# The same operations and waits in another order on all engines of a convolution and matching-pursuit kernel

## The chip, the cores and the metric

One Trainium2 chip, one of its cores. The metric is the device time of one execution in microseconds; lower is better.

## What is computed

Sixteen images of 64 channels and 128 x 128 pixels go through two residual layers, each on a group-normalised copy of its input (32 groups, eps 1e-5). The first is a circular 3 x 3 convolution, written with FFTs in the reference. The second cuts the image into 4 x 4 patches of all channels (1024 numbers), codes each by orthogonal matching pursuit over 512 unit-norm atoms in five greedy steps, and puts the patches back together.

```python
h_bar = (D.T @ X).T
for k in range(1, 6):
    scores = abs(h * ~mask)
    index = argmax(scores, axis=1)
    mask[bidx, index] = True
    # row of a progressive Cholesky factor L from G[I, index]
    ...
    y = solve_triangular(L, h_bar[I]); x_stack = solve_triangular(L.T, y)
    h = h_bar - einsum('bk,bkn->bn', x_stack, G[I])
recon = D @ coeffs
...
x = x + conv(gn(x), weight)
x = x + omp(gn(x), dictionary)
```

## The kernel before

An image has 1024 patches, which are 8 tiles of 128 partitions; four tiles make a group g (0 or 1). One pursuit step k of one group of one image is a *unit*, and there are 160 of them. Three lists say in which order the units of several images are interleaved: HEAD (18 units), UNITS (10 units, used once for each of eleven periods) and TAIL (32 units). A period i holds, in order, n0 to n9, written (images back, g, k): n0 (1,0,0), n1 (2,1,3), n2 (1,0,1), n3 (2,1,4), n4 (1,0,2), n5 (1,1,0), n6 (1,0,3), n7 (1,1,1), n8 (1,0,4), n9 (1,1,2). So while two older images are in the pursuit, a newer one goes through convolution and correlation, and a still older one is reconstructed.

Each engine has its own instruction stream, written by a function `period(i)` for that engine, and runs it in order; semaphores join the engines. Where the work around the units stands is set by tables of numbers. Each engine's table is keyed by a place in the unit list.

- **VectorE.** A unit is `project` (u L1245, h L1254: subtracts the orthogonalised rows from h; none at k = 0) and `search` (maximum of each of four tiles L1105, its index L1114, then `which` L1117, `pos` L1119, `cell` L1123, `hsel` L1128). VECTOR_PLAN puts pieces between them, at key 16 n + s, s being the place in the unit: "al" are steps of the Cholesky algebra (L1153 to L1185, for k = 4 also L1221 and L1226), "ce" builds a one-hot coefficient tile (L1002, L1010), "pk" adds an atom to the patch sum of a group's last tile (L1023), "gn" makes normalisation factors and weights, among them the copy `shift` (L1070).
- **ScalarE.** Four scores per unit, absolute values of h into one of two score buffers (L969). SCALAR_PLAN adds, after score t of unit n at key 4 n + t: "st" statistics passes (L635), "ev" the eviction of a convolution round with its residual (L922), "z" the normalised patches of a tile, two instructions each, into one of two z buffers (L900), "h" the copy of a correlation result (L910), "ct" (L860) and "c0" (L869) for the coefficients, "ps" the first atom of a patch sum (L877), "re" a reconstruction copied to `rb` (L888).
- **GpSimd.** Only transfers. `find_cells` gathers 4 k single numbers per partition of the Gram matrix (L778), `find_rows` four rows of 512 numbers of it (L794), `fetch` an atom (L817, "get"), `add` an accumulating store of half a group's reconstruction to the output (L802). For a unit the cells come first, then its rows; ADD_PLAN puts gets and adds between a unit's cells and rows (key n) or behind its rows (key n + 0.5).
- **TensorE.** Written out as calls in `head`, `period` and `tail`: `correlate` (patches times dictionary, 16 matrix products a tile, L1335, "corr"), `convolve` (one of eight rounds, L1391 to L1400, "conv"), `turn` (transposes a coefficient tile, L1303), `recon` (L1321, L1323), `average` and `bias` (L1372, L1377). Correlations and reconstructions share three PSUM banks; BANKS says which takes which.

`bank_of` looks a bank up; the order on an engine is nothing but the loop over units and the table:

```python
between(-1)
for n, (back, g, k) in enumerate(order):
    if k > 0:
        find_cells(i - back, g, k)
    between(n)
    if k < KMAX - 1:
        find_rows(i - back, g, k)
    between(n + 0.5)
```

ScalarE's score waits for h of its tile and, from the third tile on, for the maximum of two tiles earlier:

```python
if t > 1:
    act.wait_ge(top_found[g], at(img, STEPS, k * T + t - 1))
act.activation(score[t % 2][:], h[:, g * T + t, 0:ATOMS], ACT.Abs).then_inc(score_ready[g], 1)
for b, what in plan.get(n * T + t, ()):
    extra(what, i - b)
```

Of the kernel before, what the change touches and what calls it, by code (L numbers as in the profile page):

```python
# [1752 lines left out]
```

## Time and profile before

| what | us |
|---|---|
| time, median of 3 runs | 3295.68 (3295.4 to 3302.02) |
| the profiled execution's own time | 3296.47 |
| its span | 3294.3 |
| head, up to the first search of the first period | 522.5 |
| eleven periods | 2085.6 |
| tail | 686.2 |

| engine | busy us of the span | share |
|---|---|---|
| TensorE matmul | 2872.8 | 87% |
| VectorE | 2594.3 | 79% |
| GpSimd | 2091.0 | 63% |
| ScalarE | 1786.3 | 54% |

The shares are means over the whole span. Because each engine runs in order and waits for others, a busy share says little about which engine ends a stretch; for that one looks at what an instruction waited for, which the profile gives in brackets as idle time and releaser. "issue" there means that the profile shows nothing that it waited for.

### The profile page before, as it was taken

To read this page: it belongs to the slowest core of one execution; us is meant where nothing else is said; L and a number is where in the kernel's file an instruction comes from. 1 tells how busy PE (TensorE), PEld (TensorE's weight loads), DVE (VectorE), ACT (ScalarE), POOL (GpSimd) and SP (SyncE) were. 2 spreads that over 40 slices of the span, in tenths; PEclk is the share of its full clock that TensorE was granted. 3 is DMA by queue.
4 is the path that set the end of the run, shared out by engine and by line. 5 is a ranking of instruction groups with operands and counts; after the bars stand their busy time and mean duration, and the time that the engine had idled before them with its cause. 6 is when DMAs were issued, how large, how long until landed. Compare 5 with 4: busy or idle time off the path is not lost.

```text
span 3294.3 us, 34009 instructions
## 1 busy us (share of the span) xinstructions
PE 2872.8 (87%) x9552; PEld 1315.8 (40%) x9552; DVE 2594.3 (79%) x6666; ACT 1786.3 (54%) x2995; POOL 2091.0 (63%) x2005
## 2 busy tenths in 40 slices
PE   4998879899989899989999989999999998986456
PEld 1343334344434344444434444444434434443233
DVE  1246887887888788888978888888878988888884
ACT  4456554746556465646646564655646564454232
POOL 0035666667767776676766676776776667767752
PEclk9998989999999999999999999999999999998778
DMA  4434535545556454654656454555645463544344
GB/s 148 143 101 169 200 121 177 160 142 172 157 182 199 160 159 134 198 169 152 184 172 183 142 183 144 174 158 186 199 156 156 141 192 113 155 143 109 99 119 96
DMA packets 161948, 514.31 MB, mean 156 GB/s; under 512 B 58464, under 2 KB 58720, under 8 KB 144736
## 3 DMA queue, kind: packets, MB, share of 16 engines
q0 software_dynamic: 114048, 288.08, 32.1%
q1 hardware_dynamic: 47712, 224.06, 19.0%
q8 instruction: 77, 1.26, 0.2%
q14 instruction: 111, 0.91, 0.1%
HBM read 373.58 MB, written 138.41 MB: 155 GB/s over the span
## 4 chain that ended last, share of the span: by engine, by line
POOL 37%; DVE 22%; issue 15%; PE 12%; DMA 9%; ACT 3%; POOLq 0%; ACTq 0%; DVEq 0%
POOL v L778 31%; DVE u L1245 7%; DVE idx L1114 5%; DMA u<-marked_rows,which 4%; PE gen_ps L1321 4%; POOL u L794 4%; DVE top L1105 4%; DMA atom<-atom_rows,which 3%; PE conv_ps L1391 3%; DVE h L1254 3%; DMA v<-gram_rows,cell 2%; PE gen_ps L1335 2%; POOL atom L817 1%; PE conv_ps L1398 1%; PE gen_ps L1352 1%
## 5 line engine op out<-in xcount | busy, mean ns | idle before, releaser
L778 POOL DMA_INDIRECT v<-gram_rows,cell x1256 | 1336.0, 1064 | 688.6 <-issue 360.6
L1335 PE MATMUL gen_ps<-dn,z 128*128 128x512 f32 x2048 | 926.1, 611 | 62.5 <-ACT z L900 59.6
L969 ACT ACTIVATE score<-h 128x512 f32<-128x512 f32 x640 | 384.3, 605 | 928.8 <-DVE h L1254 589.5
L1321 PE MATMUL gen_ps<-ct,dt 128*128 128x384 f32 x2048 | 766.7, 524 | 69.0 <-ACT rb L888 29.1
L1391 PE MATMUL conv_ps<-xh,wc 128*128 128x512 f32 x1536 | 731.8, 628 | 90.2 <-ACT xa L922 74.1
L794 POOL DMA_INDIRECT u<-marked_rows,which x504 | 509.0, 1010 | 188.3 <-issue 152.9
L1335 PEld LDWEIGHTS gen_ps<-dn,z 128*128 128x128 f32 x2048 | 395.3, 196 | 568.4 <-issue 495.5
L1245 DVE SCALAR_TENSOR_TENSOR u<-u,nl 128x512 f32<-128x512 f32 x748 | 515.4, 746 | 75.0 <-DMA u<-marked_rows,which 73.6
L1321 PEld LDWEIGHTS gen_ps<-ct,dt 128*128 128x128 f32 x2048 | 397.5, 205 | 383.7 <-issue 162.6
L1105 DVE MAX8 top<-score 128x8 f32<-128x512 f32 x640 | 420.5, 688 | 109.9 <-ACT score L969 99.5
L1391 PEld LDWEIGHTS conv_ps<-xh,wc 128*128 128x128 f32 x1536 | 300.3, 201 | 466.0 <-issue 464.9
L1114 DVE FIND_INDEX8 idx<-h 128x8 uint32<-128x520 f32 x640 | 434.2, 692 | 0.0
L1254 DVE SCALAR_TENSOR_TENSOR h<-u,na,h 128x512 f32<-128x512 f32 x504 | 353.8, 744 | 8.9 <-DMA u<-marked_rows,which 8.6
L1400 PE MATMUL conv_ps<-xh,wq 64*64 64x512 f32 x1536 | 359.3, 597 | 0.0
L1398 PE MATMUL conv_ps<-xh,wq 64*64 64x512 f32 x1536 | 359.2, 597 | 0.0
L900 ACT ACTIVATE z<-xa,fac 128x512 f32<-128x512 f32 x256 | 293.0, 1254 | 58.1 <-PE gen_ps L1335 49.9
L888 ACT ACTIVATE rb<-gen_ps 128x512 f32<-128x512 f32 x256 | 268.8, 1105 | 89.9 <-PE gen_ps L1323 72.0
L1010 DVE SCALAR_TENSOR_TENSOR ce<-hot,xc,ce 128x512 f32<-128x512 f16 x384 | 276.6, 746 | 13.5 <-ACT ce L869 6.7
L922 ACT ACTIVATE xa<-conv_ps,shift 128x1024 f32<-128x1024 f32 x128 | 141.6, 1106 | 185.4 <-PE conv_ps L1400 185.3
L817 POOL DMA_INDIRECT atom<-atom_rows,which x160 | 168.3, 1052 | 57.9 <-issue 46.9
L1398 PEld LDWEIGHTS conv_ps<-xh,wq 64*64 64x64 f32 x1536 | 102.0, 131 | 238.5 <-issue 238.5
L1023 DVE SCALAR_TENSOR_TENSOR atom<-atom,xc 128x1024 f32<-128x1024 f32 x128 | 163.4, 1276 | 28.0 <-DMA atom<-atom_rows,which 23.0
(122 smaller groups left out, 2056.6 us busy)
## 6 DMA issues: line engine op xcount, KB each, us to landing
xh<-x_paired SPq DMA_DIRECT2D x128, 650.0 KB, 4.9
y_rows<-xa SPq DMA_DIRECT2D x64, 1024.0 KB, 9.1
y_rows<-rb POOLq DMA_DIRECT2D x64, 1024.0 KB
xs<-x_pairs SPq DMA_DIRECT2D x120, 512.0 KB
v<-gram_rows,cell POOLq DMA_INDIRECT x1256
u<-marked_rows,which POOLq DMA_INDIRECT x504, 4.2
xa<-x_pairs SPq DMA_DIRECT2D x4, 1024.0 KB, 8.0
atom<-atom_rows,which POOLq DMA_INDIRECT x160, 8.8
```

The lines of the kernel that those rows point to most:

```text
L778: pool.indirect_dma_start(v[:, g, k - 1, j, t:t + 1], None, cells, bass.IndirectOffsetOnAxis(ap=cell[:, g, k // (KMAX - 1), j, t:t + 1], a ...
L794: pool.indirect_dma_start(kept(img, g, k, t), None, marked, bass.IndirectOffsetOnAxis(ap=which[:, img % CO_RING, g, k, t:t + 1], axis=0))\
L969: act.activation(score[t % 2][:], h[:, g * T + t, 0:ATOMS], ACT.Abs).then_inc(score_ready[g], 1)
L1105: dve.max(top8[:, t, :], score[t % 2][:]).then_inc(top_found[g], 1)
L1114: dve.max_index(idx8[:, t, :], h[:, g * T + t, ATOMS:HW], h[:, g * T + t, :]).then_inc(located[g], 1)
L1245: dve.scalar_tensor_tensor(kept(img, g, k, t), kept(img, g, j, t), nl[:, g, k - 1, j, t:t + 1], kept(img, g, k, t), ALU.mult, ALU.add).the ...
L1254: dve.scalar_tensor_tensor(hh, kept(img, g, k, t), na[:, img % 2, g, k, t:t + 1], hh, ALU.mult, ALU.add)\
L1321: pe.matmul(to[:, 0:TURNED * P], dt_[:, a, d, :], ct[:, g % CT_RING, a, :], start=(a == 0), stop=(a == NA - 1))
L1335: last = pe.matmul(to[:], z[:, t % 2, d // PATCH, d % PATCH, :], dn[:, d, :], start=(d == 0), stop=(d == ND - 1))
L1391: pe.matmul(conv_ps[:, a], wc[:, tap, a * CIN:a * CIN + P], rows[:, a + 1:a + 2 * CP:2, tap:tap + W], start=(tap == 0), stop=False)
L1398: pe.matmul(conv_ps[above, a], wq[second, tap, :], rows[second, a:a + 2 * CP - 1:2, tap:tap + W], start=False, stop=(tap == TAPS - 1))
L1400: last = pe.matmul(conv_ps[below, a], wq[first, tap, :], rows[first, a + 2:a + 2 * CP + 1:2, tap:tap + W], start=False, stop=(tap == TAPS ...
```

## The change

The arithmetic, the units, their order and the semaphores stay. What is new are the numbers in nine tables (VECTOR_PLAN, SCALAR_PLAN and ADD_PLAN for head, period and tail), the bank tables, and the order of the calls in TensorE's `head`, `period` and `tail`. The numbers come from a planner that was given longer issue and landing times for GpSimd's transfers. The tables are a line shorter in all, so a line of the kernel after is the line before less one.

```diff
 ADD_PLAN = {
-    0: [(3, ("get", 1, 3)), (3, ("get", 1, 4))], 1.5: [(2, ("get", 0, 0)), (2, ("get", 0, 1)), (2, ("get", 0, 2))],
-    2.5: [(3, ("add", 0, 1))], 5.5: [(3, ("add", 1, 0)), (2, ("get", 0, 3)), (2, ("get", 0, 4))],
-    6.5: [(3, ("add", 1, 1))], 7: [(2, ("get", 1, 0))],
-    7.5: [(2, ("get", 1, 1)), (2, ("get", 1, 2)), (2, ("add", 0, 0))],
+    0.5: [(3, ("get", 1, 4))], 2.5: [(3, ("add", 0, 1)), (2, ("get", 0, 0)), (2, ("get", 0, 1)), (2, ("get", 0, 2))],
+    4.5: [(2, ("get", 0, 3))], 5.5: [(2, ("get", 0, 4)), (3, ("add", 1, 0))], 7: [(2, ("get", 1, 0))],
+    7.5: [(3, ("add", 1, 1)), (2, ("get", 1, 1)), (2, ("get", 1, 2))], 9.5: [(2, ("add", 0, 0)), (2, ("get", 1, 3))],
 }
...
 SCALAR_PLAN = {
...
-    15: [(1, ("z", 6)), (1, ("z", 7)), (1, ("h", 4)), (1, ("h", 5)), (2, ("c0", 0, 0))], 16: [(2, ("c0", 0, 1))],
...
+    16: [(0, ("st", 10)), (1, ("h", 4)), (1, ("z", 7)), (2, ("ps", 0))], 18: [(1, ("h", 5))],
...
 VECTOR_PLAN = {
...
-    114: [(2, ("al", 1, 4, 2)), (2, ("pk", 0, 3)), (2, ("al", 1, 4, 1)), (2, ("ce", 0, 1, 1)), (2, ("pk", 0, 4))],
...
+    115: [(2, ("pk", 0, 3))], 116: [(2, ("ce", 0, 1, 1)), (2, ("ce", 0, 1, 2))], 118: [(2, ("pk", 0, 4))],
...
             def period(i):
...
                 correlate(i - 1, 6)
                 correlate(i - 1, 7)
                 convolve(i, 5)
                 recon(i - 3, 1, 0)
+                convolve(i, 6)
                 recon(i - 3, 1, 1)
+                turn(i - 2, 0, 0)
                 recon(i - 3, 1, 2)
-                convolve(i, 6)
                 recon(i - 3, 1, 3)
                 convolve(i, 7)
```

On GpSimd, in a period, before, from n1's twelve cells to the 24 cells of n3 and n4 (v are cells, u rows, atom a fetch, y_rows the store):

```order
L778 DMA v<-gram_rows,cell 128x1 x12
L794 DMA u<-marked_rows,which 128x512 x4
L817 DMA atom<-atom_rows,which 128x1024 x3
L778 DMA v<-gram_rows,cell 128x1 x4
L794 DMA u<-marked_rows,which 128x512 x4
L802 DMA y_rows<-rb 128x2048
L778 DMA v<-gram_rows,cell 128x1 x24
```

The same stretch now:

```order
L777 DMA v<-gram_rows,cell 128x1 x12
L793 DMA u<-marked_rows,which 128x512 x4
L777 DMA v<-gram_rows,cell 128x1 x4
L793 DMA u<-marked_rows,which 128x512 x4
L801 DMA y_rows<-rb 128x2048
L816 DMA atom<-atom_rows,which 128x1024 x3
L777 DMA v<-gram_rows,cell 128x1 x24
```

The three fetches have moved from between n1's rows and n2's cells to behind n2's rows and the store.

On ScalarE, before, from n3's four scores to n4's second (z two instructions a tile, `h<-gen_ps` a copied correlation, `ce` a "c0"):

```order
L969 ACTIVATE score0<-h 128x512
L969 ACTIVATE score1<-h 128x512
L969 ACTIVATE score0<-h 128x512
L969 ACTIVATE score1<-h 128x512
L900 ACTIVATE z<-xa,fac1 128x128x4 x4
L910 ACTIVATE h<-gen_ps1 128x512
L910 ACTIVATE h<-gen_ps2 128x512
L869 ACTIVATE ce<-hot,xc 128x512
L969 ACTIVATE score0<-h 128x512
L869 ACTIVATE ce<-hot,xc 128x512
L969 ACTIVATE score1<-h 128x512
```

The same stretch now (`few1` is a "st", `atom` a "ps", `rb` a "re"):

```order
L968 ACTIVATE score0<-h 128x512
L968 ACTIVATE score1<-h 128x512
L887 ACTIVATE rb<-gen_ps0 128x512
L968 ACTIVATE score0<-h 128x512
L968 ACTIVATE score1<-h 128x512
L968 ACTIVATE score0<-h 128x512
L634 ACTIVATE few1,minus_shift1<-sums1 128x4
L909 ACTIVATE h<-gen_ps1 128x512
L899 ACTIVATE z<-xa,fac0 128x128x4 x2
L876 ACTIVATE atom<-atom,xc 128x1024
L968 ACTIVATE score1<-h 128x512
```

Of the two tiles z(1,6) and z(1,7) behind n3's scores one has gone to a place ahead of them, and the other stands between n4's first and second score.

On ScalarE, before, from n5's last score to n6's first (`xs` and `junk_sums` are passes of "st", `xa` is "ev 6", `ce` a "c0"):

```order
L969 ACTIVATE score1<-h 128x512
L888 ACTIVATE rb<-gen_ps2 128x512
L888 ACTIVATE rb<-gen_ps0 128x512
L635 ACTIVATE junk_sums,sums1<-xa,minus_shift1 128x1024
L635 ACTIVATE xs,sums0<-xs 128x1024
L635 ACTIVATE xs,sums0<-xs,minus_shift0 128x1024
L635 ACTIVATE xs,sums0<-xs 128x1024
L635 ACTIVATE xs,sums0<-xs,minus_shift0 128x1024
L869 ACTIVATE ce<-hot,xc 128x512
L922 ACTIVATE xa,sums1<-conv_ps,shift 128x2x512
L969 ACTIVATE score0<-h 128x512
```

Now, from "ev 6" to n6's first score; three passes of "st" stand between n5's last score and this:

```order
L921 ACTIVATE xa,sums1<-conv_ps,shift 128x2x512
L634 ACTIVATE xs,sums0<-xs 128x1024
L634 ACTIVATE xs,sums0<-xs,minus_shift0 128x1024
L634 ACTIVATE few0,mv<-sums0 128x8
L634 ACTIVATE few0,shifted0<-sums0 128x8
L634 ACTIVATE few0,shifted0<-mv,minus_shift0 128x1
L688 ACTIVATE mv<-shifted0 128x1
L691 ACTIVATE mv<-avg,mv 128x3
L859 ACTIVATE ct<-ct_ps 128x4x128
L634 ACTIVATE junk_sums,sums1<-xa,minus_shift1 128x1024
L968 ACTIVATE score0<-h 128x512
```

The two reconstruction copies have moved behind n6's scores, and "ev 6" now has statistics and a "ct" behind it, ahead of the score.

## Rows read from the trace of the kernel before

**Rows 1.** Busy time by engine, count, TensorE clock, DMA share: all eleven periods; one period.

```profile
522.50:2608.10 2085.60, 1930.14 (x6497) 885.34 (x6499) 1757.40 (x4554) 1217.23 (x2043) 1451.69 (x1391) 0.95 0.55 168
1452.50:1640.90 188.40, 177.38 (x594) 81.08 (x593) 158.65 (x413) 110.91 (x188) 131.51 (x127) 0.95 0.55 168
```

**Rows 2.** Lines of GpSimd, nine periods: count, busy us, mean ns; idle before, releasers.

```profile
L778 POOL DMA_INDIRECT v<-gram_rows,cell x720 | 769.9, 1069 | 371.9 <-issue 208.0 <-DVE cell L1123 163.3 <-PE gen_ps L1323 0.6
```

**Rows 3.** GpSimd in order of time: start, us, operation, idle before.

```profile
1700.22 0.94 POOL L817 DMA_INDIRECT atom<-atom_rows,which  x1 [0.30 <-issue]
...
1704.51 1.03 POOL L778 DMA_INDIRECT v<-gram_rows,cell  x1 [0.30 <-issue]
```

**Rows 4.** Waits of GpSimd, nine periods: us in total, times, longest.

```profile
POOL v L778 <- DVE cell L1123: 163.3, 36, 9.5
```

**Rows 5.** The page, chain that ended last, share by line.

```profile
POOL v L778 31%; DVE u L1245 7%; DVE idx L1114 5%; DMA u<-marked_rows,which 4%; PE gen_ps L1321 4%; POOL u L794 4%; DVE top L1105 4%; DMA atom<-atom_rows,which 3%; PE conv_ps L1391 3%; DVE h L1254 3%; DMA v<-gram_rows,cell 2%; PE gen_ps L1335 2%; POOL atom L817 1%; PE conv_ps L1398 1%; PE gen_ps L1352 1%
```

**Rows 6.** VectorE in order of time, ends of searches: n8, n1, n3, n6, n8.

```profile
1623.81 0.17 DVE L1117 TENSOR_TENSOR which<-idx 128x4 uint32<-128x4 uint32 x1
...
1677.15 0.17 DVE L1117 TENSOR_TENSOR which<-idx 128x4 uint32<-128x4 uint32 x1
...
1719.64 0.17 DVE L1117 TENSOR_TENSOR which<-idx 128x4 uint32<-128x4 uint32 x1
...
1770.43 0.17 DVE L1117 TENSOR_TENSOR which<-idx 128x4 uint32<-128x4 uint32 x1
...
1814.07 0.17 DVE L1117 TENSOR_TENSOR which<-idx 128x4 uint32<-128x4 uint32 x1
```

**Rows 7.** VectorE in order of time, waits in n3 (two) and n6.

```profile
1707.96 2.08 DVE L1245 SCALAR_TENSOR_TENSOR u<-u,nl 128x512 f32<-128x512 f32 x3 [1.26 <-DMA u<-marked_rows,which]
...
1715.20 0.16 DVE L1162 SCALAR_TENSOR_TENSOR nl<-v,rd 128x4 f32<-128x4 f32 x1 [1.30 <-issue]
...
1753.67 0.16 DVE L1153 TENSOR_TENSOR tmp<-nl,v 128x4 f32<-128x4 f32 x1 [2.84 <-DMA v<-gram_rows,cell]
```

**Rows 8.** ScalarE in order of time, from n3 to n6.

```profile
1714.53 4.35 ACT L900 ACTIVATE z<-xa,fac 128x512 f32<-128x512 f32 x4
...
1723.32 0.60 ACT L969 ACTIVATE score<-h 128x512 f32<-128x512 f32 x1 [1.72 <-DVE h L1254]
...
1757.85 1.11 ACT L922 ACTIVATE xa<-conv_ps,shift 128x1024 f32<-128x1024 f32 x1 [2.90 <-PE conv_ps L1400]
...
1760.12 0.60 ACT L969 ACTIVATE score<-h 128x512 f32<-128x512 f32 x1 [1.07 <-DVE h L1254]
...
1765.42 1.20 ACT L969 ACTIVATE score<-h 128x512 f32<-128x512 f32 x2 [2.24 <-DVE top L1105]
...
1766.56 0.19 ACT L635 ACTIVATE few<-sums 128x8 bf16<-128x8 f32 x1
```

**Rows 9.** TensorE in order of time: a correlation; corr 6 and 7; a reconstruction.

```profile
1697.80 7.13 PE L1335 MATMUL gen_ps<-dn,z 128*128 128x512 f32 x16
...
1716.85 16.84 PE L1335 MATMUL gen_ps<-dn,z 128*128 128x512 f32 x32 [3.57 <-ACT z L900]
...
1744.32 2.75 PE L1321 MATMUL gen_ps<-ct,dt 128*128 128x384 f32 x8
```

**Rows 10.** Busy time by engine, TensorE clock, around corr 6 and 7.

```profile
1713.30:1734.00 20.70, 17.15 (x34) 7.50 (x35) 19.03 (x48) 16.21 (x27) 13.11 (x13) 0.84 0.43 94
```

**Rows 11.** Lines of ScalarE, nine periods.

```profile
L888 ACT ACTIVATE rb<-gen_ps 128x512 f32<-128x512 f32 x144 | 150.7, 1107 | 22.9 <-PE gen_ps L1323 16.7 <-DMA y_rows<-rb 6.1
L635 ACT ACTIVATE xs<-xs,minus_shift 128x1024 f32<-128x1024 f32 x72 | 82.7, 1149 | 2.3
```

**Rows 12.** Waits of VectorE, nine periods.

```profile
DVE shift L1070 <- PE conv_ps L1377: 13.2, 7, 2.6
DVE atom L1023 <- DMA atom<-atom_rows,which: 12.1, 10, 2.0
```

**Rows 13.** The page, DMA issues: count, KB each, median us to landing.

```profile
u<-marked_rows,which POOLq DMA_INDIRECT x504, 4.2
```

More of the change, by code:

```diff
@@ L1451, in head @@
                 correlate(i - 2, 5)
                 turn(i - 3, 0, 0)
+                convolve(i - 1, 3)
+                correlate(i - 2, 6)
+                turn(i - 3, 0, 1)
+                correlate(i - 2, 7)
                 convolve(i - 1, 4)
-                turn(i - 3, 0, 1)
-                correlate(i - 2, 6)
-                correlate(i - 2, 7)
                 convolve(i - 1, 5)
+                convolve(i - 1, 6)
                 turn(i - 3, 0, 2)
-                convolve(i - 1, 6)
@@ L1473, in period @@
             def period(i):
                 correlate(i - 1, 3)
+                recon(i - 3, 0, 3)
+                recon(i - 3, 0, 4)
+                convolve(i, 1)
                 turn(i - 3, 1, 0)
[L1476 to L1478 removed]
+                convolve(i, 2)
                 recon(i - 3, 0, 5)
                 recon(i - 3, 0, 6)
[L1481 removed]
                 recon(i - 3, 0, 7)
+                turn(i - 3, 1, 1)
@@ L1483, in period @@
                 correlate(i - 1, 4)
                 convolve(i, 3)
+                convolve(i, 4)
+                turn(i - 3, 1, 2)
                 correlate(i - 1, 5)
-                turn(i - 3, 1, 2)
-                convolve(i, 4)
                 correlate(i - 1, 6)
@@ L1497, in period @@
                 recon(i - 3, 1, 4)
-                turn(i - 2, 0, 0)
+                average(i, 1)
+                turn(i - 2, 0, 1)
                 recon(i - 3, 1, 5)
-                average(i, 1)
+                average(i + 1, 0)
                 recon(i - 3, 1, 6)
                 recon(i - 3, 1, 7)
-                average(i + 1, 0)
-                turn(i - 2, 0, 1)
+                correlate(i, 0)
+                correlate(i, 1)
                 turn(i - 2, 0, 2)
+                bias(i + 1, (i + 1) % 2)
@@ L1539, in tail @@
                 recon(i - 5, 1, 2)
                 recon(i - 5, 1, 3)
-                convolve(i - 2, 7)
                 recon(i - 5, 1, 4)
                 recon(i - 5, 1, 5)
+                convolve(i - 2, 6)
+                convolve(i - 2, 7)
+                turn(i - 4, 0, 2)
                 recon(i - 5, 1, 6)
                 recon(i - 5, 1, 7)
-                turn(i - 4, 0, 2)
                 average(i - 2, 1)
+                average(i - 1, 0)
+                correlate(i - 2, 0)
@@ L1560, in tail @@
                 recon(i - 4, 0, 5)
-                recon(i - 4, 0, 6)
                 convolve(i - 1, 0)
                 convolve(i - 1, 1)
-                recon(i - 4, 0, 7)
-                convolve(i - 1, 2)
+                recon(i - 4, 0, 6)
+                turn(i - 4, 1, 0)
                 turn(i - 4, 1, 1)
                 correlate(i - 2, 4)
+                convolve(i - 1, 2)
+                recon(i - 4, 0, 7)
+                turn(i - 4, 1, 2)
                 correlate(i - 2, 5)
@@ L1569, in tail @@
                 convolve(i - 1, 3)
+                convolve(i - 1, 4)
                 correlate(i - 2, 6)
-                turn(i - 4, 1, 2)
+                turn(i - 3, 0, 0)
                 correlate(i - 2, 7)
-                convolve(i - 1, 4)
+                convolve(i - 1, 5)
                 recon(i - 4, 1, 0)
-                turn(i - 3, 0, 0)
+                convolve(i - 1, 6)
+                convolve(i - 1, 7)
+                turn(i - 3, 0, 1)
                 recon(i - 4, 1, 1)
-                convolve(i - 1, 5)
@@ L1616, in tail @@
                 recon(i - 3, 1, 6)
-                turn(i - 2, 0, 2)
                 recon(i - 3, 1, 7)
@@ L1631, in tail @@
                 recon(i - 2, 1, 1)
+                recon(i - 2, 1, 2)
                 turn(i - 1, 0, 0)
-                recon(i - 2, 1, 2)
+                turn(i - 1, 0, 1)
                 recon(i - 2, 1, 3)
@@ L1637, in tail @@
                 recon(i - 2, 1, 6)
-                turn(i - 1, 0, 1)
+                recon(i - 2, 1, 7)
                 turn(i - 1, 0, 2)
-                recon(i - 2, 1, 7)
                 recon(i - 1, 0, 0)
```

130 lines of the change are left out of this document (58 added, 72 removed), and 481 rows, old and new, of tables (BANKS, HEAD_SCALAR_PLAN, HEAD_VECTOR_PLAN, SCALAR_PLAN).

## The prediction

> **What bounds the kernel now.** I read the stage table first [rows 1]: the eleven repeated periods take 2085.60 of the 3294.3 us, so a period is what has to be priced; the single one shown takes 188.40 us. In it TensorE is busy 177.38 us, VectorE 158.65, GpSimd 131.51 and ScalarE 110.91. None is full, yet a GpSimd gather costs its 1069 ns [rows 2] and then a 0.30 us gap for issue [rows 3], so the 127 transfers of a period occupy about 127 x 1.37 = 174 us. What idle time GpSimd has left is mostly a wait for new cells from a search: 163.3 us in nine periods, 18.1 a period [rows 4]. The chain that ended last agrees: the cell gathers of L778 alone hold 31% of it [rows 5]. So the program goes round a loop: VectorE's search finds cells, GpSimd issues their gathers, they land, VectorE's algebra and projection use them, ScalarE makes the scores, VectorE searches again. TensorE and ScalarE's filler count where they stand ahead of a score.
>
> I cut the period by the end of a search ("which", L1117) [rows 6], with units named n0 to n9 as in the kernel: n8 at 1623.81, then n1 at 1677.15, n3 at 1719.64, n6 at 1770.43, n8 at 1814.07. That makes n8 to n1 53.3, n1 to n3 42.5, n3 to n6 50.8 and n6 to n8 43.6 us, 190.3 together: a longer turn than the 188.40 of the table.
>
> **n8 to n1: nothing.** After n8's search GpSimd has 16 + 8 cells and n9's rows to issue, 28 x 1.37 = 38 us, and n1's projection needs the last of them. The change keeps this order and moves only an accumulating store and one atom fetch behind it, ahead of n0's rows, where GpSimd has time before n1's cells. I take 0; the bounds are -0.5 and +1.4, one transfer's place in the queue. The ScalarE and TensorE work moved in this part lies beside those 38 us.
>
> **n1 to n3: -0.8.** The three atom fetches between n1's rows and n2's cells go behind n2's rows. Before, they hold n2's cells from 1700.22 to 1704.51, 4.3 us [rows 3]. These cells landed 1.30 us too late for n3's algebra, whose row "nl" has that idle time in front of it at 1715.20 [rows 7]; the profile puts it to "issue", and nothing but the last cells was outstanding for that operation. This wait goes. What is late next are n1's rows: their 1.26 us at 1707.96 [rows 7] stays, since those rows are issued as early as before, and VectorE has less to do ahead of them now that the algebra of (1,3) stands behind n2's search. So of 1.30 us I keep 0.8, between nothing and all of it. The displaced fetches wait for nothing and feed atom updates much later.
>
> **n3 to n6: +1.6.** This is where the change can cost. Before, ScalarE makes z(1,6) and z(1,7) in one run after n3's last score, 4.35 us from 1714.53, and corr 6 and 7 on TensorE wait for it 3.57 us, then take 16.84 us [rows 8, 9]; one correlation at the full clock takes 7.13 [rows 9], so 2.6 us of that is the lower clock after the pause (granted clock of the stretch 0.84 [rows 10]). Now z(1,6) comes ahead of n3's scores, but z(1,7) comes after n4's first score, behind h(1,4). n4's first score ended 1723.92 - 1719.64 = 4.3 us after n3's search [rows 6, 8]. Add 0.4 for two column sums of 0.19, 0.6 for h(1,4) and 2.2 for z(1,7), half the 4.35: corr 7 starts 7.5 us after n3's search. TensorE has finished corr 6 by then: without the pause it would start at 1716.85 - 3.57 = 1713.28 and end 7.1 us later, 0.7 us after n3's search, so TensorE idles 6.8 us, in place of 3.57.
>
> What follows on TensorE? Before, 1757.85 - 1716.85 = 41.0 us lie between the start of corr 6 and the eviction ev 6 [rows 8, 9]: corr 6, corr 7, conv 5, three reconstructions, conv 6. Now only corr 7, conv 5, one reconstruction and conv 6 stand between, so 41.0 - 7.1 - 2 x 2.75 = 28.4, with the lower clock's 2.6 us still in. ev 6 then starts at 7.5 + 28.4 = 35.9 after n3's search, where it was 38.2: TensorE has caught up. But ScalarE now has ev 6 (1.11), the two passes of st 7 (1.15 each or a little less), its column sums, one ct and the pass of st 14 (1.15) ahead of n6's first score. The long ones make 4.6 us; the column sums and ct, some nine operations of 0.19 to 0.60, I put at 2.4, so 7.0 together (an estimate from [rows 8, 11]). n6's first score starts at 42.9, before at 1760.12, 40.5. Behind it come one pass of st 15 (1.2), two reconstruction copies at 1107 ns [rows 11] and one short c0 (0.6) ahead of the third score, so that starts at 42.9 + 0.6 + 1.2 + 0.6 + 2.8 = 48.1; before, it started at 1765.42 and the search ended 5.0 us later [rows 6, 8]. n6's search ends at 53.1 instead of 50.8: +2.3. Two "hot" operations that stood ahead of n4's projection move, and n4's first score may come some 0.7 us earlier, which the whole chain inherits: I take +1.6. The other bound is the gathers: before, n6's algebra waited 2.84 us for n4's cells, to 1753.67 [rows 7]; they are issued no later now, and of the work between them and the search one atom update of 1.3 us moves ahead. If ScalarE did not matter, n3 to n6 would lose 1.3. Bounds -1.3 and +2.3.
>
> **n6 to n8: -1.5.** The atom updates pk(0,3) and pk(0,4) move behind n7's first and last maximum, the fetch of (0,3) goes ahead of n5's rows, and the gn step that copies "shift" moves from the end of n7 to n8's third maximum. Their waits were 12.1 us for atoms and 13.2 for shift in nine periods, 2.8 a period [rows 12]. But n8's projection also needs n6's twelve cells and four rows, 16 x 1.37 = 22 us of issue plus a landing, so not all of it is gained: half, between nothing and 2.8.
>
> A row of 256 KB took 4.2 us to land by the median [rows 13], which is the kind of number that the change was fitted to. The Trainium skill, "DMA: Bandwidth & Descriptors", section "Anatomy of one DMA — SWDGE (gpsimd) path", fits one transfer with about 2.0 us plus bytes over 436e3 per us, an estimate of 2.6 us for such a row; by that, the longer times would be wrong and only spread fill over waits that aren't there, and the sum would be 0. The trace stands against the page here.
>
> **Sum.** 0 - 0.8 + 1.6 - 1.5 = -0.7 us a period, x 11 = -7.7. Head (522 us) and tail (686 us) are reordered in the same way, with gains and losses that I can't sign: 0, with 10 either way, about five of the 2 to 3 us waits that either holds. The profiled execution took 3296.47 us, 0.8 above the median of 3295.68; 3296.47 - 7.7 - 0.8 = 3288.
>
> **Rivals.** First, **slower**: the chain z(1,7), corr 7, conv 5, conv 6, ev 6, n6's scores decides in full, and nothing is won elsewhere because what is taken from VectorE's waits returns as waits for rows. It decides once ev 6 starts later than about 33.5 us after n3's search. For it: TensorE's pause nearly doubles, and the lower clock may cost its 2.6 us once more. Against it: two reconstructions leave the chain. Price +2.3 x 11 = 25, so 3321; with a second 2.6 us, 3349. Second, **clearly faster**: ScalarE's fill isn't late, and the gathers set the pace everywhere with the waits gone: (-1.3 - 1.3 - 2.8) x 11 = -59, so 3236; at two thirds of that, 3256. For it: TensorE catches up 2.3 us before ev 6. Against it: seven us of ScalarE's work ahead of a score. Third, **no change**: GpSimd issues the same 127 transfers a period, gains and losses cancel, and the time stays within 6.6 us (0.2%, about what a measurement of this kernel can tell from no change): 3296.
>
> **How the numbers follow.** The mixed case around 3288 gets 0.40; its own range, 3275 to 3301, is split 0.24 faster and 0.16 within. The slower rival gets 0.33, the faster 0.20, no change 0.07; of the page's rule I make no more than this last. Faster is 0.24 + 0.20 = 0.44, within 0.16 + 0.07 = 0.23, slower 0.33. The range for 8 in 10 runs from 3248, leaving out the best third of the faster rival, to 3328, just beyond the slower rival's 3321.
>
> **What would show it.** In the profile after: n2's cells right behind n1's rows; no idle time ahead of "nl" in n3; corr 7 behind a pause of 6 to 7 us; n6's first score about 43 us after n3's search, with ScalarE busy ahead of it; no atom wait in n7; n1 to n3 near 41.7, n3 to n6 near 52.4, n6 to n8 about 1.5 shorter in the mean. If n3 to n6 stays at 50.8 or below, the ScalarE term was wrong; if n8 to n1 moves by over 1 us, I missed a queue there; if the period is as said and the total isn't, head or tail differ by more than 10 us.

## The result and the profile after

The kernel after takes 3192.52 us by the median of 3 runs (3181.33 to 3194.2), before 3295.68: a ratio of 0.9671, 95% interval [0.9633, 0.971]. The prediction was 3288, with a range down to 3248. The profiled execution of the kernel after took 3194.20 us, its span is 3192.4. Its first period begins 523.9 us into the span (before 522.5), the eleven periods take 1993.64 us where they took 2085.60 [rows 1], and 674.9 us remain for the tail (before 686.2). So 92 of the 102 us between the two spans are won in the periods, 11 in the tail, and the head lost 1.4. The same table of busy times, for all eleven periods and for the one that starts at 1611.44:

```profile
523.89:2517.53 1993.64, 1868.74 (x6467) 858.79 (x6467) 1766.66 (x4555) 1212.88 (x2043) 1435.28 (x1387) 0.98 0.57 175
1611.44:1792.20 180.76, 168.03 (x582) 77.49 (x582) 159.90 (x415) 110.48 (x186) 130.78 (x127) 0.99 0.57 176
```

The period shown has gone from 188.40 to 180.76 us. VectorE's and GpSimd's work is the same to 1.3 us, and what went is VectorE's idle time, from 29.8 us to 20.9. TensorE is busy 9.4 us less, with a granted clock of 0.99 instead of 0.95 of its 2.4 GHz; its own idle time in this period is not less (12.7 us, before 11.0). GpSimd, too, waits less for the cells of a search, over the nine periods in the middle 83.5 us where it was 163.3 [rows 2, 4]; 9.3 us a period, from 18.1:

```profile
L777 POOL DMA_INDIRECT v<-gram_rows,cell x720 | 757.6, 1052 | 290.5 <-issue 206.9 <-DVE cell L1122 83.5
```

The rows that end the searches n8, n1, n3, n6 and n8, on VectorE in order of time, answer to [rows 6] (a line of the kernel after is the line before less one):

```profile
1575.60 0.17 DVE L1116 TENSOR_TENSOR which<-idx 128x4 uint32<-128x4 uint32 x1
...
1628.84 0.17 DVE L1116 TENSOR_TENSOR which<-idx 128x4 uint32<-128x4 uint32 x1
...
1666.98 0.17 DVE L1116 TENSOR_TENSOR which<-idx 128x4 uint32<-128x4 uint32 x1
...
1718.78 0.17 DVE L1116 TENSOR_TENSOR which<-idx 128x4 uint32<-128x4 uint32 x1
...
1756.40 0.17 DVE L1116 TENSOR_TENSOR which<-idx 128x4 uint32<-128x4 uint32 x1
```

Taken as means over the nine periods in the middle, from the start times of such rows:

| stretch | before | after | change | predicted |
|---|---|---|---|---|
| n8 to n1 | 53.7 | 53.6 | -0.1 | 0 |
| n1 to n3 | 42.7 | 38.6 | -4.1 | -0.8 |
| n3 to n6 | 50.9 | 51.5 | +0.6 | +1.6 |
| n6 to n8 | 41.2 | 37.8 | -3.4 | -1.5 |
| period | 188.6 | 181.5 | -7.1 | -0.7 |

The first and the last of the eleven, which share their resources with head and tail, went from 195.1 to 177.3 and from 194.0 to 184.9. Two runs below that take as long as the kernel before (e2, e3) have 188.4 and 188.0 in the first, so part of its 17.8 us may be this one execution. VectorE's waits in the nine periods (us in total, times, longest) answer to [rows 12]:

```profile
DVE tmp L1152 <- DMA v<-gram_rows,cell: 52.5, 26, 4.4
DVE top L1104 <- ACT score L968: 49.9, 35, 6.2
DVE u L1244 <- DMA u<-marked_rows,which: 34.1, 34, 3.6
...
DVE nl L1161 <- issue: 1.8, 4, 0.7
```

Neither atoms nor `shift` have a row any more; they had 12.1 and 13.2 us. In n6 to n8 VectorE's idle time has gone from 4.2 us a period to 1.2; what went are the waits that it had there: 1.35 atoms, 1.46 `shift`, 0.5 cells, 0.2 scores. The wait at `nl` is 1.8 us, from 8.7. VectorE in n3, n4 and n6 of the period shown answers to [rows 7]:

```profile
1647.39 0.21 DVE L1152 TENSOR_TENSOR tmp<-nl,v 128x8 f32<-128x8 f32 x1 [1.85 <-DMA v<-gram_rows,cell]
...
1678.90 1.30 DVE L1104 MAX8 top<-score 128x8 f32<-128x512 f32 x2 [4.95 <-ACT score L968]
...
1705.69 1.42 DVE L1244 SCALAR_TENSOR_TENSOR u<-u,nl 128x512 f32<-128x512 f32 x2 [1.80 <-DMA u<-marked_rows,which]
```

n3 waits 1.85 us for the cells of its algebra, behind n2's search and not inside it, and no longer for rows or for `nl`. n4 has a new wait of 4.95 us for a score. n6 waits 1.80 us for rows. On ScalarE and TensorE, z(1,7) and the instructions that [rows 8, 9] show for before:

```profile
1670.73 2.32 ACT L899 ACTIVATE z<-xa,fac 128x512 f32<-128x512 f32 x2
1677.23 1.15 ACT L876 ACTIVATE atom<-atom,xc 128x1024 f32<-128x1024 f32 x1 [4.17 <-DMA atom<-atom_rows,which]
...
1701.81 1.11 ACT L921 ACTIVATE xa<-conv_ps,shift 128x1024 f32<-128x1024 f32 x1 [2.52 <-PE conv_ps L1399]
...
1708.46 0.60 ACT L968 ACTIVATE score<-h 128x512 f32<-128x512 f32 x1
...
1713.77 1.20 ACT L968 ACTIVATE score<-h 128x512 f32<-128x512 f32 x2 [0.56 <-DVE top L1104]
```

```profile
1673.11 7.13 PE L1334 MATMUL gen_ps<-dn,z 128*128 128x512 f32 x16 [2.00 <-ACT z L899]
```

corr 7 starts 6.1 us after n3's search, behind a pause of 2.00 us, and takes 7.13 us, at the higher clock of 2.4 GHz (granted clock 1.00 from 1666.98 to 1680.30). corr 6, ahead of it, ended 4.1 us after n3's search, because conv 4 now stands ahead of corr 5. ev 6 starts 34.8 us after n3's search and n6's first score 41.5. n4's score waits because the first atom of a patch sum, ahead of it on ScalarE, waits 4.17 us for its fetch.

### The profile page after: what moved, and what is told of

Read it like the earlier page. It is cut to its first block, busy times and chain, and to the rows that moved or that the text cites. A ratio compares the mean times of both kernels' runs of the same rounds, so it can differ in the third digit from the quotient of the medians.

```text
span 3192.4 us, 34009 instructions
## 1 busy us (share of the span) xinstructions
PE 2794.4 (88%) x9552; PEld 1282.0 (40%) x9552; DVE 2605.6 (82%) x6666; ACT 1782.1 (56%) x2995; POOL 2071.0 (65%) x2005
## 3 DMA queue, kind: packets, MB, share of 16 engines
q8 instruction: 77, 1.26, 0.2%
## 4 chain that ended last, share of the span: by engine, by line
POOL 33%; DVE 26%; issue 15%; PE 12%; DMA 9%; ACT 4%; ACTq 0%; POOLq 0%; DVEq 0%
POOL v L777 29%; DVE u L1244 6%; DVE idx L1113 6%; DMA u<-marked_rows,which 4%; DVE top L1104 4%; POOL u L793 4%; PE conv_ps L1390 4%; PE gen_ps L1334 3%; DVE h L1253 3%; DMA v<-gram_rows,cell 3%; PE gen_ps L1320 2%; PE conv_ps L1397 2%; ACT score L968 1%; DMA atom<-atom_rows,which 1%; DVE ce L1009 1%
## 5 line engine op out<-in xcount | busy, mean ns | idle before, releaser
L777 POOL DMA_INDIRECT v<-gram_rows,cell x1256 | 1315.9, 1048 | 592.5 <-issue 360.2
L1334 PE MATMUL gen_ps<-dn,z 128*128 128x512 f32 x2048 | 914.7, 603 | 49.7 <-ACT z L899 38.1
L1320 PE MATMUL gen_ps<-ct,dt 128*128 128x384 f32 x2048 | 743.1, 511 | 70.0 <-ACT ct L859 41.0
L1390 PE MATMUL conv_ps<-xh,wc 128*128 128x512 f32 x1536 | 693.3, 600 | 79.4 <-ACT xa L921 77.7
L1334 PEld LDWEIGHTS gen_ps<-dn,z 128*128 128x128 f32 x2048 | 387.7, 193 | 526.5 <-issue 476.8
L1320 PEld LDWEIGHTS gen_ps<-ct,dt 128*128 128x128 f32 x2048 | 388.9, 199 | 376.9 <-issue 135.6
L1390 PEld LDWEIGHTS conv_ps<-xh,wc 128*128 128x128 f32 x1536 | 285.2, 190 | 449.2 <-issue 447.2
L887 ACT ACTIVATE rb<-gen_ps 128x512 f32<-128x512 f32 x256 | 275.7, 1100 | 122.6 <-PE gen_ps L1322 75.0
L816 POOL DMA_INDIRECT atom<-atom_rows,which x160 | 171.0, 1069 | 74.9 <-issue 47.1
```

What stands on the lines that cost most here:

```text
L777: pool.indirect_dma_start(v[:, g, k - 1, j, t:t + 1], None, cells, bass.IndirectOffsetOnAxis(ap=cell[:, g, k // (KMAX - 1), j, t:t + 1], a ...
L1320: pe.matmul(to[:, 0:TURNED * P], dt_[:, a, d, :], ct[:, g % CT_RING, a, :], start=(a == 0), stop=(a == NA - 1))
L1334: last = pe.matmul(to[:], z[:, t % 2, d // PATCH, d % PATCH, :], dn[:, d, :], start=(d == 0), stop=(d == ND - 1))
L1390: pe.matmul(conv_ps[:, a], wc[:, tap, a * CIN:a * CIN + P], rows[:, a + 1:a + 2 * CP:2, tap:tap + W], start=(tap == 0), stop=False)
```

## What sets the landing of n1's rows

The prediction held that n1's rows land no earlier than before. SP's queue shows what it didn't look at. Before, in the period with n1's search at 1677.15, SP's bulk transfers (512 KB of `xs`, 650 KB of `xh`, 1 MB of `y_rows` each):

```profile
1688.01 7.29 SPq L614 DMA_DIRECT2D xs<-x_pairs  x3
1697.93 0.33 SPq L618 DMA_DIRECT2D xh<-x_paired  x1
1699.17 0.82 SPq L753 DMA_DIRECT2D y_rows<-xa  x2
```

After, with n1's search at 1628.84:

```profile
1651.72 0.33 SPq L613 DMA_DIRECT2D xs<-x_pairs  x1
1652.09 0.46 SPq L617 DMA_DIRECT2D xh<-x_paired  x1
1652.65 0.85 SPq L752 DMA_DIRECT2D y_rows<-xa  x2
```

They used to be issued from 10.9 us after n1's search on, into the landing of n1's cells, and at 20.8 and 22.0 us, onto n1's rows, whose last issue is some 21.8 us after that search; now they follow the last issue (21.3), at 22.9 to 23.8, and of the loads of `xs` one is at 6.1 and the next with them. The four rows of n1 in each, 256 KB a row, from issue to landing (count, median us), first before, then after:

```profile
u<-marked_rows,which POOLq DMA_INDIRECT x4, 7.8
```

```profile
u<-marked_rows,which POOLq DMA_INDIRECT x4, 3.7
```

7.8 us against 3.7 here; as means over the nine middle periods these medians are 8.5 against 4.7. What releases these transfers is not GpSimd: `xh` and `y_rows` wait for convolutions on TensorE and their evictions, `xs` for statistics on ScalarE. That the traffic beside the rows makes the difference is not shown by these two traces alone, as much else has moved; the run with conv 3 later, below, tests it.

The Trainium skill, "DMA: Bandwidth & Descriptors", section "Anatomy of one DMA — SWDGE (gpsimd) path", fits one transfer with 2.0 us plus bytes over 436e3 per us, an estimate of 2.6 us for a row; 3.7 and 7.8 us are both above it.

## Experiments

Three theories, each with its own forecast in the expectations. A: each edit to one engine's order removes a wait of its own, and the gains add. B: bulk transfers that move away from gathers make the gain. C: GpSimd's number of transfers ends every stretch, and waits only move. The times of the kernel before beside these runs had medians of 3288.1 to 3294.8; the ratios are taken to them. "Stretch" figures are means over the nine middle periods of a run's trace.

### Single edits on the kernel before

The fetches:

```diff
-    1.5: [(2, ("get", 0, 0)), (2, ("get", 0, 1)), (2, ("get", 0, 2))],
-    2.5: [(3, ("add", 0, 1))], ...
+    2.5: [(3, ("add", 0, 1)), (2, ("get", 0, 0)), (2, ("get", 0, 1)), (2, ("get", 0, 2))], ...
```

> The kernel before with one edit: in the repeated periods the three atom fetches go from between n1's rows and n2's cells to behind n2's rows, as in the kernel after. Theory A (order on GpSimd): n2's cells are issued some 4 us earlier, the wait at 'nl' in n3 (1.0 us a period in the mean) goes and the rows of n1, no longer landing beside 1.5 MB of atoms, keep less of their 1.8 us wait; n1 to n3 shrinks by 1.0 to 2.7 us, the time by 11 to 30 us (3266 to 3285). Theory B (what holds n1's cells and rows is the bulk loading of SP's queue): only the 'nl' wait goes, at most 11 us (3285), and n1's rows still land in some 8 us. Theory C (GpSimd's number of transfers binds): no change, 3296.

3277.96 us, ratio 0.9955 [0.9937, 0.9974]. n2's first cell follows n1's search by 23.6 us instead of 27.1, the wait at `nl` is gone, and the wait for rows is 1.6 us a period as it was (1.8). n1 to n3 is 41.6. This is the wait that the prediction priced, and theory B's reading of it.

The algebra:

```diff
-    42: [(2, ("al", 0, 4, 2)), (3, ("ce", 1, 1, 4)), (2, ("al", 0, 4, 1)), (2, ("al", 1, 3, 2))],
-    43: [(2, ("al", 1, 3, 1)), (2, ("al", 0, 4, 2))], 44: [(2, ("al", 1, 3, 1)), (2, ("al", 0, 4, 1))],
+    42: [(2, ("al", 0, 4, 2)), (3, ("ce", 1, 1, 4)), (2, ("al", 0, 4, 1))],
+    43: [(2, ("al", 0, 4, 2))], 44: [(2, ("al", 1, 3, 4)), (2, ("al", 0, 4, 1))],
```

> The kernel before with one edit: the algebra of (1,3), which waits 4.5 us a period for n1's cells inside n2's search, goes behind the end of that search. Theory A (order on VectorE decides): the cells land when they land, and only one index pass (0.7 us) and a few short steps come into the wait; n1 to n3 -0.7, time -8 us (3288). Rival A2 (the whole wait is covered): -4.5 a period, -50 us (3246). Theory B (the landing decides): 0 to -8 us, the wait moves behind the search with nearly its full length.

3290.40, ratio 1.0003 [0.9984, 1.0022]. n2's search ends 4.5 us earlier and n3 comes 4.4 us later behind it: n1 to n3 is 42.6. The wait for cells is 3.3 us in n3 where 4.5 were in n2, and those for rows and at `nl` are 0.5 longer together. The wait has moved.

The statistics, on ScalarE:

```diff
-    5: [(0, ("ev", 1)), (3, ("c0", 1, 2))], ...
+    5: [(0, ("ev", 1)), (3, ("c0", 1, 2)), (-1, ("st", 1))], ...
-    9: [(0, ("ev", 2)), (3, ("re", 0, 7)), (3, ("ct", 1, 1))],
-    11: [(-1, ("st", 1)), (1, ("z", 5)), (-1, ("st", 2)), (-1, ("st", 3)), (0, ("ev", 3))],
+    9: [(-1, ("st", 2)), (0, ("ev", 2)), (3, ("re", 0, 7)), (3, ("ct", 1, 1))],
+    11: [(1, ("z", 5)), (-1, ("st", 3)), (0, ("ev", 3))],
```

> The kernel before with one edit: ScalarE's statistics passes st 1 and st 2 of the next image go from behind n2's last score to behind n1's second and n2's second score, as in the kernel after, so SP's loads of xs that wait for them start earlier than the landing of n1's cells and rows. Theory B (collision with SP's bulk loads): n1's last cells land 1 to 2 us earlier and n1's rows in 4 to 5 instead of 8 us; n1 to n3 -1.5 to -3.5, time -15 to -38 us (3258 to 3281). Theory A (order alone): the passes stand ahead of n1's and n2's scores and cost up to 2 us there; 0 to +20 us.

3296.39, ratio 1.0009 [0.9994, 1.0024]. The mechanism is there and the gain isn't: n1's cells are used 18.7 us after n1's search instead of 20.7, exactly as in the kernel after, but the wait for n1's rows goes from 1.8 to 2.7 us and scores make n2 wait 2.1 (before 0.9). `xh` and `y_rows` are still issued at 19.6 and 20.8 us, onto those rows.

The steps of n7 and n8 on VectorE:

```diff
-    114: [(2, ("al", 1, 4, 2)), (2, ("pk", 0, 3)), (2, ("al", 1, 4, 1)), (2, ("ce", 0, 1, 1)), (2, ("pk", 0, 4))],
+    114: [(2, ("al", 1, 4, 3)), (2, ("ce", 0, 1, 1))], 115: [(2, ("pk", 0, 3))],
-    118: [(2, ("al", 1, 4, 1))],
+    118: [(2, ("al", 1, 4, 1)), (2, ("pk", 0, 4))],
-    127: [(1, ("al", 0, 3, 1)), (-1, ("gn", 0, 2))],
+    127: [(1, ("al", 0, 3, 1))], 133: [(-1, ("gn", 0, 2))],
```

> The kernel before with one edit on VectorE: the atom updates (0,3) and (0,4) go behind n7's first and last maximum, and the step that copies 'shift' from n7's end to n8's third maximum, as in the kernel after. Theory A (VectorE is what ends n6 to n8, and its waits are pure loss): atoms 1.35 and shift 1.46 us a period go; n6 to n8 -2.8, time -31 us (3265). Rival (n6's cells and rows are late next, as in the prediction): half of it, -15 us (3280), and new waits for cells or rows of 1.4 us a period in n7 or n8.

3431.98, ratio 1.0426 [1.0405, 1.0447]: 4% slower, which no theory had. n6 to n8 did become 1.9 us shorter, but n9 waits 12.4 us a period for scores. TensorE, VectorE and ScalarE in one period:

```profile
1680.86 6.79 PE L1391 MATMUL conv_ps<-xh,wc 128*128 128x512 f32 x12 [10.12 <-issue]
```

```profile
1680.62 0.14 DVE L1070 COPY shift<-conv_ps 128x1 f32<-128x1 f32 x1
```

```profile
1693.31 1.09 ACT L888 ACTIVATE rb<-gen_ps 128x512 f32<-128x512 f32 x1 [12.74 <-PE gen_ps L1323]
```

conv 0 of the next image pauses 10.12 us and starts 0.1 us after the copy `shift` ends, which by the kernel's text it needs (the profile puts the pause to "issue"); behind it on TensorE stand two reconstructions, on ScalarE their copies, and behind those n9's scores. GpSimd's store of the same copies holds n8's cells as well: the first comes 14.8 us after n8's search, before 0.80. In the kernel after, conv 0 stands behind three correlations and ahead of these reconstructions, and the store behind n9's rows.

The atoms alone, without the step with `shift` (and the fetch of (0,3) at 4.5, ahead of n5's rows):

> The kernel before with the atom updates (0,3), (0,4) of n7 moved as in the run before, the fetch of (0,3) ahead of n5's rows, and the step with 'shift' left at n7's end. If the step with 'shift' alone made the loss of 141 us (TensorE's conv 0 of the next image waits for its copy, and a reconstruction and ScalarE's copies stand behind it), this one has no wait for atoms (1.35 us a period) and gains 11 to 17 us (3274 to 3280). If the atom updates made the loss, it is slower than 3400.

3306.27, ratio 1.0048 [1.0034, 1.0063]: still slower than the kernel before. So the step with `shift` made some 126 of the 141 us, but the atom updates aren't free either. No wait for atoms is left, and the wait for `shift` (DVE, nine periods) has gone from 13.2 to 30.1 us:

```profile
DVE shift L1070 <- PE conv_ps L1377: 30.1, 9, 4.2
```

The first reconstruction of a group needs its last atom update, and the bias product that gives `shift` stood behind two reconstructions; g2, below, tests this.

### Edits together

The fetches, the algebra and the statistics:

> The kernel before with three of the edits tried alone: fetches behind n2's rows, algebra of (1,3) behind n2's search, st 1 and st 2 early. Theory D (they only work together: the cells land earlier through the early statistics, the algebra behind the search takes the wait's place, the rows land earlier without the atoms beside them): n1 to n3 goes from 42.7 to 38.6 us as in the kernel after, 11 x 4.1 = -45 us, 3246 against 3290. Rival (the parts add up as measured alone: -15, +1, +3 us): 3279. A result between says which part of n1 to n3 needs yet another edit, such as the order of TensorE's convolutions, which releases SP's loads.

3276.06, ratio 0.9952 [0.9931, 0.9973], no more than the fetches alone. n1's cells land early (used at 18.7), n2's cells too (first at 22.6), and n3 now waits 4.3 us for n1's rows. One period, with n1's search at 1471.66, VectorE and SP:

```profile
1495.50 0.75 DVE L1244 SCALAR_TENSOR_TENSOR u<-u,nl 128x512 f32<-128x512 f32 x1 [3.25 <-DMA u<-marked_rows,which]
1498.30 2.08 DVE L1244 SCALAR_TENSOR_TENSOR u<-u,nl 128x512 f32<-128x512 f32 x3 [2.04 <-DMA u<-marked_rows,which]
```

```profile
1489.75 0.33 SPq L617 DMA_DIRECT2D xh<-x_paired  x1
1490.98 1.04 SPq L752 DMA_DIRECT2D y_rows<-xa  x2
```

`xh` and `y_rows` are issued 18.1 and 19.3 us after n1's search, while n1's rows are issued (17.5 to 21.3). Hence the fourth edit, on TensorE:

```diff
-                convolve(i, 3)
                 correlate(i - 1, 5)
+                convolve(i, 3)
```

> The three edits of f1_three_parts and a fourth on TensorE: conv 3 goes behind corr 5. Theory E (TensorE's order sets the time of SP's bulk transfers, and these decide when n1's rows land): in f1 conv 3 ended as n1's rows were being issued and released 2.65 MB of SP's transfers onto them, and n3 waited 4.3 us a period for rows; with conv 3 some 7 us later these transfers follow the rows, n3's wait for rows falls below 1.5 us, n1 to n3 goes from 41.5 to 38 to 39.5 us, the time from 3276 to 3235 to 3255. Rival (the rows are held by GpSimd's own issue): the wait stays at 4 us and the time at 3276. If the wait goes and the time stays, n3's scores wait for ScalarE, which now stands at the eviction of conv 3.

3243.41, ratio 0.987 [0.9842, 0.9898]. n3's wait for rows falls from 4.3 to 0.9 us a period, n1 to n3 is 38.0, shorter than in the kernel after; n3 to n6 has 51.5. `y_rows` is issued 27.8 us after n1's search (at 1452.26):

```profile
1480.10 1.04 SPq L752 DMA_DIRECT2D y_rows<-xa  x2
```

The rows themselves are issued as in f1, 17.5 to 21.3 us after n1's search in both. Their landing (count, median us), in the period shown of f1 and then of this run:

```profile
u<-marked_rows,which POOLq DMA_INDIRECT x4, 8.5
```

```profile
u<-marked_rows,which POOLq DMA_INDIRECT x4, 3.7
```

As means over nine periods it is 7.8 and 3.6 us. The issue is the same and one convolution's place differs, so theory E is shown: the time of a convolution, by the bulk transfers that it releases on SP's queue, decides when GpSimd's gathers land. By the ratios, edits that alone are worth 15, 0 and 0 us are worth 43 together with TensorE's, which was not tried alone.

The other stretch, with f2's edits and the bias product first:

```diff
+                bias(i + 1, (i + 1) % 2)
                 recon(i - 2, 0, 0)
                 recon(i - 2, 0, 1)
-                bias(i + 1, (i + 1) % 2)
```

> The edits of f2_atoms_only and one on TensorE: the bias product, whose result 'shift' VectorE waits for, goes ahead of the reconstructions (0,0) and (0,1) of the next group. Theory F (in f2 the later atom update held back reconstruction (0,0), and the bias product stood behind it): the wait for 'shift' falls from 3.3 us a period to under 0.5, no wait for atoms comes back, n6 to n8 goes from 42.7 to 39 us, time 3306 to 3265 to 3275. Rival (the bias product waits for what VectorE makes just before): the wait stays at 2 to 3 us, 3295 to 3306.

3288.90, ratio 1.0005 [0.9991, 1.002]. The waits for `shift` and for atoms are both gone and n6 to n8 is 39.1, as theory F (the bias product stood too late) said; but n8 to n1 grew from 53.7 to 56.4, and the time is not the 3265 to 3275 expected. And both groups of edits together:

> The edits of g1_conv3_later and g2_bias_first together on the kernel before. If n1 to n3 and n6 to n8 are separate places, the gains add: about 3215 to 3235, that is over half of the 98 to 103 us of the whole change. If they interlock (the later conv 3 delays the chain to n6's and n8's scores), less than the better of the two alone plus 10 us.

3254.10, ratio 0.9905 [0.9872, 0.9938]: no better than the first group, with 2.2 us lost between n8 and n1 and n6 to n8 at 40.1. GpSimd in the run before this one, behind n8's search at 1428.43:

```profile
1430.62 0.98 POOL L802 DMA_DIRECT2D y_rows<-rb  x1 [3.33 <-ACT rb L888]
1431.90 1.49 POOL L778 DMA_INDIRECT v<-gram_rows,cell  x1 [0.30 <-issue]
```

n8's first cell comes 3.5 us after its search, behind a store that waits for ScalarE's copy. Over nine periods it is 3.05 us, where it was 0.80. n8's cells open the longest run of gathers of a period, so all that follows is late by it. The store behind n9's rows, as in the kernel after:

```diff
-    7.5: [(2, ("get", 1, 1)), (2, ("get", 1, 2)), (2, ("add", 0, 0))],
+    7.5: [(2, ("get", 1, 1)), (2, ("get", 1, 2))], 9.5: [(2, ("add", 0, 0))],
```

> g2_bias_first with one more edit on GpSimd: the store of the first half of group 0 goes from ahead of n8's cells to behind n9's rows, as in the kernel after. Theory G (the store, waiting for ScalarE's copy of a reconstruction, holds n8's cells): n8's first cell follows n8's search by 0.7 us again, n8 to the next n1 goes from 56.4 back to 53.7 us, period 186.1, time 3289 to 3255 to 3265. Rival (the loss is in rows or cells landing later beside other transfers): n8 to n1 stays at 55.5 or more, time 3280 to 3290.

3285.88, ratio 0.9973 [0.9963, 0.9983]. n8 to n1 is back at 53.9, as said, but the time misses the 3255 to 3265 expected, as n1 to n3 went to 43.8: n1's cells are used 22.0 us after its search. SP's queue tells why (n1's search at 1477.19):

```profile
1494.22 0.41 SPq L618 DMA_DIRECT2D xh<-x_paired  x1
1495.46 1.04 SPq L753 DMA_DIRECT2D y_rows<-xa  x2
```

`xh` and `y_rows` are issued 17.0 and 18.3 us after that search; over nine periods 17.4 and 18.6, where the run without this edit has 20.1 and 21.4. They now meet n1's last cells, issued at 16.9, and all of its rows, which land in 9.1 us instead of 5.7. It is theory E's collision once more, here read from the trace and not tested by a run of its own. In the next run, with conv 3 later, `y_rows` is issued at 28.2 and the rows land in 3.8.

> g3_six_parts with the same edit on GpSimd. Theory G: both gains stand, n1 to n3 about 38.0, n6 to n8 about 39.3, n8 to n1 53.7, period 181.7 to 182.5, time 3254 to 3215 to 3228, some two thirds of the whole change. Rival: another wait takes the place; 3240 or more.

3241.56, ratio 0.9837 [0.9816, 0.9857]: n1 to n3 38.2, n6 to n8 40.0, n8 to n1 54.0, period 183.8 (before 188.6, after 181.5). In the middle periods seven edits give 4.8 of the 7.1 us, in the whole kernel half of the gain, 1.6%; the 3215 to 3228 expected is missed and the rival's 3240 or more came. What is left in a middle period lies in n6 to n8, where n7 waits 1.9 us for scores that it doesn't wait for in the kernel after. The tail is 6.7 us longer than before, where the kernel after's is 11.3 shorter; it is as long in h1 (692.2), and 685 to 689 in the runs without the later store.

### Edits undone in the kernel after

z(1,7) ahead of n4's first score:

```diff
+    15: [(1, ("z", 7))],
-    16: [(0, ("st", 10)), (1, ("h", 4)), (1, ("z", 7)), (2, ("ps", 0))], ...
+    16: [(0, ("st", 10)), (1, ("h", 4)), (2, ("ps", 0))], ...
```

> The kernel after with one edit: z(1,7) goes from behind n4's first score to ahead of it, behind n3's last score. The prediction's step held that z(1,7)'s late place delays corr 7, ev 6 and n6's scores by 1.6 us a period; by it this kernel has n3 to n6 1.0 to 1.6 us shorter, -11 to -18 us (3175 to 3182). Rival (GpSimd's 24 cells and n4's rows end n3 to n6, and ScalarE only keeps up): n3 to n6 the same within 0.4 us, time within 5 us of 3192, while corr 7 waits less.

3184.72, ratio to the kernel before 0.9683 [0.9648, 0.9718], which holds the kernel after's 0.9671. corr 7's pause falls from 1.7 us a period to 0.2, and n3 to n6 is 51.2, 0.3 less, which is no more than such means differ between runs. The place of z(1,7) costs next to nothing.

The first atom of a patch sum behind n4's last score:

```diff
-    16: [(0, ("st", 10)), (1, ("h", 4)), (1, ("z", 7)), (2, ("ps", 0))], ...
+    16: [(0, ("st", 10)), (1, ("h", 4)), (1, ("z", 7))], ...
-    19: [(0, ("ev", 4)), (-1, ("st", 5)), ...
+    19: [(0, ("ev", 4)), (2, ("ps", 0)), (-1, ("st", 5)), ...
```

> The kernel after with one edit on ScalarE: the first atom of a patch sum, whose fetch it waits for between n4's first and second score, goes behind n4's last score and the eviction of conv 4. The wait of n4's maxima (4.6 us a period) goes. Theory C (GpSimd's 24 cells and n4's rows end n3 to n6): the time won in n4 comes back as waits for cells or rows in n5 and n6; n3 to n6 stays within 0.5 us of 51.5, time within 8 us of 3192. Rival (VectorE and ScalarE end it): n3 to n6 -3 to -4.6, time -33 to -50 us (3142 to 3159).

3198.39, ratio to the kernel before 0.9728 [0.9685, 0.9771]; the kernel after is not beaten. The wait for scores falls by 22.0 us in nine periods and the wait for cells in `tmp` rises by 24.7:

```profile
DVE tmp L1152 <- DMA v<-gram_rows,cell: 77.2, 25, 6.3
...
DVE top L1104 <- ACT score L968: 27.9, 35, 4.0
```

n3 to n6 is 51.7. Here theory C holds: GpSimd's 24 cells and n4's rows end that stretch.

The fetches back between n1's rows and n2's cells:

> The kernel after with one edit: the three atom fetches go back to between n1's rows and n2's cells. By what they gave on the kernel before (1.1 us a period by the wait at 'nl'), n1 to n3 gets 1 to 2 us longer, time 3192 to 3203 to 3214. If the rows of n1 land later beside the atoms too, up to 4 us, 3236. If n4's score no longer waits for the atom, n3 to n6 does not gain from it (GpSimd ends it), as in e8.

3258.38, ratio 0.9883 [0.9858, 0.9907], some 66 us more than the kernel after. n1 to n3 is 44.5, and `nl` waits 6.1 us a period (DVE, nine periods):

```profile
DVE nl L1162 <- issue: 54.7, 9, 8.1
```

The same edit is worth 0.9 us a period on the kernel before (n1 to n3 42.7 to 41.6, less what it loses later) and 5.3 here, presumably because everything else in n1 to n3 is now early. Two more things follow from this run. n1's rows land in 3.6 us with 1.5 MB of atoms behind them, so atoms aren't what slowed them. And n4's wait for scores falls from 4.6 to 0.8 us a period while n3 to n6 stays at 51.5, as in the run before.

The statistics st 1 and st 2 back behind n2's last score:

> The kernel after with one edit: the statistics passes st 1 and st 2 go back behind n2's last score, ahead of st 3, as in the kernel before. Theory B in the kernel after: SP's loads of xs again collide with n1's cells, which land 4 instead of 2.5 us after their issue, and n1's rows wait more; n1 to n3 +2 to +3.5, time +22 to +38 us (3214 to 3230). Rival (the landing has room in the kernel after): within 6 us of 3192.

3231.43, ratio 0.9812 [0.9782, 0.9843], 39 us more than the kernel after, about the size that theory B gave and not its reason. n1's cells are used 18.8 us after its search as before this edit, and its rows land in 3.5. What waits is n3's maxima, for scores that stand behind the passes on ScalarE, 3.5 us a period, in one 3.40:

```profile
1493.52 1.29 DVE L1104 MAX8 top<-score 128x8 f32<-128x512 f32 x2 [3.40 <-ACT score L968]
```

## Why the prediction was wrong, step by step

- **What bounds the kernel** was read rightly as far as it went: a loop through GpSimd's gathers and VectorE, idle time of VectorE as the loss, nothing gained in n8 to n1 (-0.1). A period issues 126 transfers, not 127, and the mean of all of them is 1046 ns where the prediction took the cells' 1069 for each: 170 us with the gaps, not 174. With the 18.1 us of waits that is nearly the whole period, so a gain had to show as less waiting of GpSimd. What the prediction lacked was SP's queue, which none of its views showed.
- **n1 to n3: -0.8.** This step failed: -4.1. Its words "What are late next are n1's rows: their 1.26 us ... stays, since those rows are issued as early as before" take the landing for a constant. The rows of n1 are issued 0.6 us earlier (21.8 to 21.3) and landed in 3.7 instead of 7.8 us in the periods shown; f1 and g1 show that the bulk transfers beside them decide this (7.8 against 3.6 us at the same issue). It also took the algebra behind n2's search for a detail; that is worth nothing alone, and with early cells and early rows it is part of the four edits that make this stretch 38.0 (g1). The mechanism named, the wait at `nl`, was right in size (e1).
- **n3 to n6: +1.6.** The sign was right, by luck: the size was too large by 1.0 and the reason wrong. The pause ahead of corr 7 is 2.00 us and not 6.8, since TensorE reached corr 5 and 6 later, and corr 7 runs at the higher clock. n6's first score comes at 41.5 us, predicted 42.9. e6 shows that z(1,7)'s place costs 0.3; e8 shows that gathers end this stretch. The rows of n4 were missed as what is late next. "The displaced fetches wait for nothing and feed atom updates much later" was wrong too: ScalarE's first atom waits 4.17 us for one, and n4 4.95 us behind it, which costs nothing because the gathers end the stretch anyway (e8, e7).
- **n6 to n8: -1.5.** The term was mis-sized: -3.4. The half that was taken off for n6's cells and rows was not needed; they land in time, and VectorE idles 1.2 us. The waits to be won were 3.5, of which the step counted 2.8. But as a mechanism it was incomplete: the same steps moved alone lose 0.5% and 4%. The atom updates need TensorE's bias product in another place (f2, g2) and the store behind n9's rows (g2, h1); that `shift` needs conv 0 in another place is read from e4 and was not tried. The prediction named the store's move alone, and took it for nothing.
- **Head and tail: 0 with 10 either way**: -9.9 together, at the edge. The four runs that undo an edit in the periods of the kernel after keep a short tail (671 to 676 us), and the runs on the kernel before, which leave the tail's tables alone, keep a long one (685 to 693). So it goes with the tail's own tables; which of them makes it stays open.
- **The sum** rested on pricing each engine's moves with the other engines' times held fixed. The faster rival, "ScalarE's fill isn't late, and the gathers set the pace everywhere with the waits gone", had the right direction, and its weight of 0.20 was too small. Its account is not what came: it had -1.3, -1.3 and -2.8 for the three stretches, measured are -4.1, +0.6 and -3.4, and even its 3236 is 43 us too long.

What stays open: which edits make the other half of the gain. By the traces the kernel after is 47.3 us shorter than the run with seven edits: 32.5 in the periods (some 2.5 in each middle one, nearly all of it in n6 to n8, and 9.5 in the first and the last together) and 18.0 in the tail, while its head is 3.3 longer.
